# Gated expert values of a two-layer block made transposed, with the route's weights as tiles and a table that places the up products

## The edit

The up products hold a block of 128 gate or up weights stationary and stream the 128 tokens, so that gate and up come out with the hidden units on the partitions and the tokens along the columns. The gated values are then in the form that the down product takes as its stationary operand; HT and its copy are gone. The route's weight of a token now varies along the columns: VectorE spreads half_gate and comb over `weights` (each partition of a block of 128 belongs to one of its four experts, 32 units each, and the host lays the experts' columns out in that order), nine transposes (RT, in three steps) turn them, ScalarE copies them out, and a third VectorE operation (GW) multiplies. In the plan, RT and GW are steps, the tails stand ahead of the heads' stream, and the table UPS_BY_HEADS gives for each number of heads scored how many up products should have been placed by then; while fewer are, the ups come first.

```diff
@@ -76,6 +76,10 @@
 GW, SW = EG * DMOE, SH // SHG
 HIDDEN_WIDTH = [SW] + [GW] * NEG + [SW]
 SHARED = {0: 0, NM - 1: 1}
+EU = P // EG
+WEIGHT_GROUPS = [[0], [1, 2, 3, 4], [5, 6, 7, 8]]
+WEIGHT_SLOT = [0 if m in SHARED else m for m in range(NM)]
+WEIGHT_TURN = [0 if m in SHARED else 1 + (m - 1) // 4 for m in range(NM)]
 L1_BANKS = 5
 NPROBS = 2
 KEYS_BY_VECTOR, QUERIES_BY_VECTOR = {(0, 1)}, {0}
@@ -1154,6 +1158,9 @@
 PAIR_SCORES = 3
 
 
+UPS_BY_HEADS = (0, 1, 1, 2, 3, 3, 3, 3, 3, 4, 5, 5, 5, 6, 7, 8, 9)
+
+
 def layer1_plan():
 
 
@@ -1171,7 +1178,7 @@
     def mu(w):
         return 2 * KT * w * 4 / 2400
 
-    cost = {"KS": 2.6, "KR": 2.6, "Q": 1.75, "R": 0.3, "HT": 0.35, "SC": 1.1, "SA": 0.9, "TA": 0.45, "TB": 0.45, "PX": 7.8,
+    cost = {"KS": 2.6, "KR": 2.6, "Q": 1.75, "R": 0.3, "RT": 0.45, "SC": 1.1, "SA": 0.9, "TA": 0.45, "TB": 0.45, "PX": 7.8,
             "WV": 1.75, "WO": 1.75, "join": 0.9, "T": 0.9}
 
     def pe_cost(s):
@@ -1196,14 +1203,16 @@
         n = s[0]
         if n in ("KS", "KR"):
             return [("pool", ("W", s[1])), ("dve", ("T", s[2]))] + ([("pe", ("T", 1))] if s == ("KS", 0, 0) else [])
-        if n in ("Q", "R", "MU"):
-            return [("dve", ("T", NC - 1))] + ([("dve", ("route", 1))] if n == "MU" and s[1] not in SHARED else [])
+        if n in ("Q", "R"):
+            return [("dve", ("T", NC - 1))]
+        if n == "RT":
+            return [("dve", ("route", 0 if s[1] == 0 else 1))]
+        if n == "MU":
+            return [("dve", ("T", NC - 1)), ("pe", ("RT", WEIGHT_TURN[s[1]]) if s[1] else ("R", 0))]
         if n == "T":
             return [("dve", ("norm", s[1]))] + ([("dve", ("T", s[1] - 1))] if s[1] else [])
-        if n == "HT":
-            return [("dve", ("G", s[1]))]
         if n == "DN":
-            return [("act", ("HT", s[1]))]
+            return [("dve", ("GW", s[1]))]
         if n in ("SC", "SA"):
             g = s[1] // (HG // 2 if n == "SC" else HG)
             need = [("dve", ("QS", g)) if g in QUERIES_BY_VECTOR else ("sp", ("MQ", g))] + [("sp", ("MK", g, c)) for c in range(NC)]
@@ -1250,7 +1259,9 @@
         if (e, n) == ("act", "MU") and s[1] >= 1:
             return [("dve", ("G", s[1] - 1))]
         if (e, n) == ("dve", "G"):
-            return [("dve", ("route", 0 if s[1] in SHARED else 1))] + ([("pe", ("HT", s[1] - 2))] if s[1] >= 2 else [])
+            return [("pe", ("DN", s[1] - 2))] if s[1] >= 2 else []
+        if (e, n) == ("dve", "GW"):
+            return [("act", ("RT", WEIGHT_TURN[s[1]]))]
         if (e, n) == ("dve", "SA") and s[1] >= NPROBS:
             return [("pe", ("TA", s[1] - NPROBS))]
         if (e, n) == ("dve", "SC") and s[1] >= NPROBS:
@@ -1263,8 +1274,6 @@
             return [("pe", ("WV", s[1] - 1))]
         if (e, n) == ("dve", "WV") and s[1] >= 1:
             return [("pe", ("WO", s[1] - 1))]
-        if (e, n) == ("act", "HT") and s[1] >= 2:
-            return [("pe", ("DN", s[1] - 2))]
         if (e, n) == ("act", "W") and s[1] >= 1:
             return [("sp", ("load_wk", s[1]))]
         return []
@@ -1297,9 +1306,9 @@
         if n == "R":
             return [[("dve", s, 0.6, (0,)), ("act", s, 0.5, ()), ("dve", ("route", 0), 0.7, ()), ("dve", ("route", 1), 4.5, ())]]
         if n == "MU":
-            return [[("act", s, 0.5, ()), ("dve", ("G", s[1]), 1.5, (0, 1))]]
-        if n == "HT":
-            return [[("act", s, 0.45, (0,))]]
+            return [[("act", s, 0.5, ()), ("dve", ("G", s[1]), 1.05, (0, 1)), ("dve", ("GW", s[1]), 0.45, ())]]
+        if n == "RT":
+            return [[("act", s, 0.3 if s[1] == 0 else 0.6, (0,))]]
         if n in ("SC", "SA"):
             chain = [("dve", s, 0.7, ())]
             if n == "SA" and s[1] % 2 == 1:
@@ -1365,21 +1374,25 @@
     turns = [("T", 1)]
     first = join + [keys[0][0], keys[0][2], keys[0][1], ("Q", 0), keys[0][3], ("R", 0)]
     tails = [(n, g) for g in range(G1) for n in ("PX", "WV", "WO")]
-    ups, downs = [("MU", m) for m in range(NM)], [(n, m) for m in range(NM) for n in ("HT", "DN")]
+    ups, downs = [("MU", m) for m in range(NM)], [("DN", m) for m in range(NM)]
+    weight_turns = [("RT", n) for n in range(len(WEIGHT_GROUPS))]
 
     later = [s for g in range(1, G1) for s in keys[g][0:2] + [("Q", g)] + keys[g][2:]]
-    streams = [turns, first, wishes, tails, downs, later, ups]
+    streams = [turns, first, weight_turns, tails, wishes, downs, later, ups]
     now = 0.0
     NO_RING = ("SC", "SA", "DN", "join", "T")
     WIDE = ("KS", "KR", "MU", "PX", "WO")
     while any(streams):
         best = None
         settle(now)
-        for rank, stream in enumerate(streams):
+        heads_scored = sum(1 for x in orders.get("pe", []) if x[0] == "SA")
+        ahead = [ups] if ups and NM - len(ups) < UPS_BY_HEADS[heads_scored] else []
+        ranked = ahead + streams
+        for rank, stream in enumerate(ranked):
             if not stream:
                 continue
             s = stream[0]
-            if s[0] in ("MU",) and s[1] >= 2 and ("pe", ("HT", s[1] - 2)) not in done:
+            if s[0] == "MU" and s[1] >= 2 and ("pe", ("DN", s[1] - 2)) not in done:
                 continue
             if s[0] in ("KS", "KR") and s[1] >= 2 and ("pe", ("SA", (s[1] - 1) * HG - 1)) not in done:
                 continue
@@ -1451,9 +1464,9 @@
     q_rot = room.take([2, 2, NQ])
     q = room.take([H1, NQ])
     probs, probs_C = room.take([NPROBS, CH]), room.take([NPROBS, CH])
-    hidden, hiddenT = room.take([2, GW]), room.take([2, GW // P, NQ])
+    hidden, weights = room.take([2, GW // P, NQ]), room.take([NEG + 1, NQ])
     headT = room.take([HG * NQ])
-    tanh = room.take([GW])
+    tanh = room.take([GW // P, NQ])
     pT_tail = buf("pT_tail", [P, 2, TAIL_T, HG, NQ // 2])
     logits, expd, soft, comb = (room.take([n]) for n in (NE + 2, NE, NE, NE))
     small = Room(mask_bf)
@@ -1489,6 +1502,7 @@
     PLAN, USE = layer1_plan()
     MOVES = 2 * HG * 16
     COMBINES = 4
+    ROUTED = (5, 5 + 10 + 2 * TOPK)
     EARLY_ROWS, LATE_ROWS = slice(0, NQ // 2), slice(NQ // 2, NQ)
     Q_SUMS = [2 * sum(1 for n in range(g + 1) if n not in QUERIES_BY_VECTOR) for g in range(G1)]
 
@@ -1657,7 +1671,8 @@
                     wait_full(act, step)
                     if m >= 1:
                         act.wait_ge(gated_done, m)
-                    nc.scalar.activation(tanh[:, 0:w], place(step)[:, 0:w], ACT.Tanh, scale=0.5).then_inc(tanh_done, 1)
+                    nc.scalar.activation(tanh[:, 0:w // P, :], place(step)[:, 0:w].rearrange("p (b q) -> p b q", q=NQ),
+                                         ACT.Tanh, scale=0.5).then_inc(tanh_done, 1)
                 elif name == "E":
                     h = step[1]
                     act.wait_ge(combined, COMBINES * (h // 2) + 2)
@@ -1682,14 +1697,12 @@
                     if g >= 1:
                         wait_full(act, ("WV", g - 1))
                     nc.scalar.copy(mixed[:, 0, :], place(step, 0)).then_inc(read_out(step, 0), 1)
-                elif name == "HT":
-                    m = step[1]
+                elif name == "RT":
+                    turned_groups = WEIGHT_GROUPS[step[1]]
                     wait_full(act, step)
-                    if m >= 2:
-                        act.wait_ge(added, m - 1)
-                    nb = HIDDEN_WIDTH[m] // P
-                    nc.scalar.copy(hiddenT[:, m % 2, 0:nb, :], place(step)[:, 0:nb * NQ]
-                                   .rearrange("p (b q) -> p b q", q=NQ)).then_inc(read_out(step), 1)
+                    nc.scalar.copy(weights[:, turned_groups[0]:turned_groups[-1] + 1, :],
+                                   place(step)[:, 0:len(turned_groups) * NQ].rearrange("p (b q) -> p b q", q=NQ)
+                                   ).then_inc(read_out(step), 1)
 
         @block.vector
         def _(dve):
@@ -1730,6 +1744,8 @@
                     else:
                         route(nc.vector.scalar_tensor_tensor(comb[:], hit[:], top_w[:, k:k + 1], comb[:], ALU.mult,
                                                              ALU.add))
+                spread = weights[:, 1:NEG + 1, :].rearrange("p m (e u) -> p (m e) u", u=EU)
+                route(nc.vector.tensor_copy(spread, comb[:].unsqueeze(2).to_broadcast([NQ, NE, EU])))
 
             for step in PLAN["dve"]:
                 name = step[0]
@@ -1805,23 +1821,29 @@
                     m = step[1]
                     up = ("MU", m)
                     w = HIDDEN_WIDTH[m]
+                    nb = w // P
+
+                    def tile_of(part):
+                        return place(up, part)[:, 0:w].rearrange("p (b q) -> p b q", q=NQ)
+
                     dve.wait_ge(tanh_done, m + 1)
                     if m >= 2:
-                        wait_full(dve, ("HT", m - 2))
-                    nc.vector.scalar_tensor_tensor(hidden[:, m % 2, 0:w], tanh[:, 0:w], 1.0, place(up, 0)[:, 0:w], ALU.add,
-                                                   ALU.mult).then_inc(gated_done, 1)
```

(57 more changed lines are left out.)

## The program it belongs to

```python
def _L1_ffn_ref(hidden_states, gate_w, gate_up_proj, down_proj, shared_gate_w, shared_up_w, shared_down_w, shared_expert_gate_w):
...
    router_logits = x @ gate_w.T                                   # x [1024, 256], 32 experts
    routing_weights = jax.nn.softmax(router_logits.astype(jnp.float32), axis=-1)
    topk_w, topk_idx = jax.lax.top_k(routing_weights, TOP_K)       # 4
    topk_w = topk_w / (jnp.sum(topk_w, axis=-1, keepdims=True) + 1e-20)
    comb = jnp.zeros((T, NUM_EXPERTS), x.dtype).at[jnp.arange(T)[:, None], topk_idx].add(topk_w)
    sh = jax.nn.silu(x @ shared_gate_w.T) * (x @ shared_up_w.T)    # 512 wide
    out0 = jax.nn.sigmoid(x @ shared_expert_gate_w.T) * (sh @ shared_down_w.T)
    def body(acc, inp):
        gu_w, dn_w, w_e = inp
        gu = x @ gu_w.T
        gate, up = (gu[:, :D_MOE], gu[:, D_MOE:])                  # 96 wide each
        h = jax.nn.silu(gate) * up
        return (acc + w_e[:, None] * (h @ dn_w.T), None)
    out, _ = jax.lax.scan(body, out0, (gate_up_proj, down_proj, comb.T))
...
def reference(...):
    x = L0_attn_X                                                  # [1, 1024, 256], float32
    xn = _layernorm(x, axis=-1)
    x = x + _L0_attn_ref(xn, ...) + _L0_ffn_ref(xn, ...)
    xn = _layernorm(x, axis=-1)
    x = x + _L1_attn_ref(xn, ...) + _L1_ffn_ref(xn, ...)
    return x
```

## Where the time went without the edit

| | before |
|---|---|
| measured | 408.44 us (407.97 to 409.84) |
| the profiled execution | 408.57 us, span 406.7 us on the slowest core, granted TensorE clock 0.991 |
| TensorE matmul / VectorE / ScalarE / GpSimd busy | 373.9 / 252.4 / 188.0 / 58.5 us |
| TensorE busy in 240 to 407 us | 159.57 of 167.0 us |
| VectorE, ScalarE busy there | 87.04, 61.34 us |
| the last score product ends | about 361 us |
| up products that start behind it | 6 of 10 (at 363.5, 369.9, 383.9, 389.9, 393.7, 399.1 us) |
| last matmul ends, last sum ends | 404.1 us, 404.6 us |

### Profiler output for the unedited kernel

The page is one execution under the profiler, slowest core; times in us unless marked ns, Lnnn a source line. Parts: engine busy times, 40 slices in busy tenths (PEclk is TensorE's granted clock), DMA queues, the critical chain, the costliest instruction groups (busy, mean ns, idle before and its releaser), DMA issues. The chain is left out here.

```text
span 406.7 us, 6868 instructions; the slowest of 8 cores (402.1 to 406.7 us)
## 1 busy us (share of the span) xinstructions
PE 373.9 (92%) x2614; PEld 254.8 (63%) x2614; DVE 252.4 (62%) x532; ACT 188.0 (46%) x361; POOL 58.5 (14%) x48
## 2 busy tenths in 40 slices
PE   0397998999999999999998898999999998999996
PEld 0276887877545545545457684785665886576774
DVE  2949996788888777763027868984273545346152
ACT  1242671147757767756643361766232361332111
POOL 0334404420000000000002062470000130000000
PEclk9998998999999999999999999999999999999999
DMA  7914653300230220200913334635220243604161
GB/s 202 321 41 107 215 170 107 107 3 9 73 79 29 55 79 10 74 1 4 334 39 123 131 85 175 194 73 149 93 99 5 70 133 98 244 1 154 41 195 53
DMA packets 17433, 42.46 MB, mean 104 GB/s; under 512 B 4444, under 2 KB 7020, under 8 KB 17144
## 3 DMA queue, kind: packets, MB, share of 16 engines
q1 hardware_dynamic: 17400, 42.02, 33.4%
HBM read 33.09 MB, written 4.33 MB: 92 GB/s over the span
## 5 line engine op out<-in xcount | busy, mean ns | idle before, releaser
L878 DVE TENSOR_REDUCE b_maxes<-bank 128x2 f32<-128x1024 f32 (+2 forms) x96 | 87.0, 952 | 21.7 <-PE bank L933 13.9
L849 ACT ACTIVATE work<-bank 128x512 f32<-128x512 f32 x125 | 69.0, 596 | 40.0 <-PE bank L933 30.7
L1035 PE MATMUL bank<-work,v_all 128*32 128x512 f32 (+3 forms) x336 | 40.2, 495 | 0.0
L1910 POOL TENSOR_TENSOR d_wk_lo<-wk_raw,spare 128x1024 fp32r<-128x1024 f32 x4 | 9.7, 2426 | 153.0 <-DVE acc L270 135.6
L1946 PE MATMUL bank<-xT_hi,spare 128*128 128x512 f32 x64 | 26.3, 411 | 1.6 <-DVE xT_lo L1557 1.6
L1980 PE MATMUL bank<-work,xqT 128*128 128x384 f32 (+1 forms) x80 | 25.8, 468 | 0.2 <-DVEq L1896 0.2
L1011 PE MATMUL bank<-xT_hi,xT_lo 50*128 50x512 f32 (+3 forms) x120 | 25.6, 426 | 0.2 <-ACT work L849 0.2
L1834 DVE CUSTOM_DVE_ANT_0 work<-bank,work 128x512 f32<-128x512 f32 x24 | 16.3, 689 | 14.6 <-PE bank L2031 9.4
L1946 PE MATMUL bank<-xT_hi,d_wk_lo 128*128 128x512 f32 x64 | 25.2, 394 | 0.0
L1946 PE MATMUL bank<-xT_lo,spare 128*128 128x512 f32 x64 | 25.2, 393 | 0.0
L2047 PE MATMUL bank<-heads,acc 128*128 128x512 f32 (+3 forms) x64 | 24.1, 519 | 0.8 <-DVE d_pT_tail L1855 0.8
(11 more groups left out here) (209 smaller groups left out, 815.2 us busy)
## 6 DMA issues: line engine op xcount, KB each, us to landing
work<-in_gu SPq DMA_DIRECT2D x8, 768.0 KB, 5.8
work<-in_down SPq DMA_DIRECT2D x8, 384.0 KB, 4.3
wk_raw<-in_w_k SPq DMA_DIRECT2D x4, 512.0 KB, 4.8
work<-in_w_q SPq DMA_DIRECT2D x4, 512.0 KB, 8.6
work<-in_w_v SPq DMA_DIRECT2D x4, 512.0 KB, 3.8
work<-x SPq DMA_DIRECT2D x32, 64.0 KB, 2.0
work<-in_w_o SPq DMA_DIRECT2D x4, 512.0 KB, 4.6
v_all<-x SPq DMA_DIRECT2D x28, 64.0 KB, 2.0
```

The lines of the kernel that those rows point to most:

```text
L849: nc.scalar.activation(probs(head, n), bank[:, E_BANK + t % 3, :], ACT.Exp, scale=SCALE0).then_inc(exped, 1)
L878: last = nc.vector.tensor_reduce(maxes[:, p % 2, c, :, i], bank[:, first:first + 2, col:col + w], AX_X, ALU.max, negate=True)
L1035: last = nc.tensor.matmul(bank[32 * h:32 * h + 32, values_bank(g, c), first - c * CH:end - c * CH], v_all[:, j, g * GH + h, :], src, start ...
```

## Timing with the edit

The kernel now needs 1.1% more time.

The changed kernel takes 412.87 us (411.82 to 415.61), against 408.61 us for the kernel before beside it; ratio 1.0113, 95% interval 1.0076 to 1.015. The forecast was 405.8 us, with a range of 403.4 to 408.9: the kernel became slower, and the sign was wrong.

The account below looks back on a forecast made before the run. TensorE was taken to bound the second layer, busy 159.57 of the last 167.0 us. Terms summed to -3.6 us, net -2.6 us with 1 us exposed, giving 405.8 us, range 403.4 to 408.9.

Parts of the forecast that it names:

- the one on VectorE: Second layer's up steps: three VectorE operations of 384 elements replace one and four short ones, about equal time, off the chain.
- The sum for TensorE: Second layer: TensorE's work and waits, -3.2 - 2.2 + 1.0 + 0.8 = -3.6 us; net -2.6 us after 1 us exposed.
- -3.2 + 1.0 us: TensorE, second layer: transposes of gated values removed, about 3.2 us; nine weight transposes added at 0.11 us each, 1.0 us.
- Four waits for ScalarE's copy: Second product's waits for ScalarE's copy of the gated values' transposes, 2.2 us in all, would be gone.
- +0.8 us: Up products on TensorE: three times as many matmuls with 128 columns, 2.67 us against 2.58 per step, over ten steps.
- The tail: Kernel's end: sums into x_own end about 2.7 us behind the last output product; with last projections' copies, 1 us exposed.
- The rival named: End and heads' chain: copies and sums exposed, 4.1 us, early up products delaying heads 2.5 us; 411.5 us; slower 0.11.

## Review

### Why the prediction was wrong

**The main cause.** The step that failed is the one on VectorE: its three operations of an up step were taken to be "about the same time, and off the chain". For nine of ten steps that holds in the main: VectorE works 1.65 us on a step of 384 columns (three operations of 0.55 us) where it worked 1.54 us, and the down product waits 0.0 us for it. The first one is on the chain, by its place in the queues. VectorE's new operation, which multiplies the gated values with the route's weights, stands ahead of the first attention scores; it waits for a 0.26 us copy on ScalarE that stands behind a cast waiting 7.7 us for a load. When the cast is done, it releases the copy and, at the same time, GpSimd's subtraction. The operation then takes 2.50 us instead of 0.42. TensorE stands 4.6 us on the slowest core (2.4 to 4.7 over the cores), and on that core its granted clock is then 0.50 from 255.2 to 261.0 us, the 1.2 GHz level; the clock fell on six of the eight cores. With nothing changed but that copy ahead of the cast, the kernel took 407.04 us instead of 412.87: ratio to the kernel before 0.9944 instead of 1.0113. So 6.9 us hang on it by the ratios (give or take 1.8 us) and 5.8 us by the medians: the measured slowdown, 1.13% or 4.6 us, and more.

**Its two parts.** With the copy left behind the cast and only GpSimd's subtraction held until the operation was done, the operation took 0.42 us and the kernel 408.95 us. By the ratios, 4.2 of the 6.9 us belong to the collision with GpSimd, with the half clock that came with it, and 2.7 to the wait for the copy, with an uncertainty of 1.6 and 1.2 us (by the medians 3.9 and 1.9 us). Without the collision TensorE still stood 0.7 to 2.7 us, and its granted clock was 1.00 on all eight cores. In the kernel before, the same kind of wait, added alone, cost 0.5% (410.94 us). The Trainium skill, "SBUF — State Buffer", section "SBUF: two separate sides", says that a VectorE operation with two SBUF inputs and a GpSimd operation that reads SBUF exclude each other, and that the second is held until the first is done. The trace agrees: GpSimd started at 251.83 us and took 2.41 us, VectorE's operation started at 252.02 and was done 0.3 us behind it. The Trainium skill, "TensorE: Matmul & The Clock Gate", section "Part 1: The HAM clock gate", says that TensorE is at half rate by default and that activity lifts it. The trace agrees in kind: the same pair of score products took 2.08 us behind the stall and 1.03 us later, at granted clocks of 0.50 and 1.00.

**The sum for TensorE was right.** Nine transposes of the weights instead of 28 of the gated values were forecast at -3.2 + 1.0 us. Their busy time went from 4.7 to 1.5 us, but a record's duration (0.17 us of busy time for each) is more than its pace (0.11 us in the chain); at that pace the 19 fewer are 2.1 us, where 2.2 were forecast. Four waits for ScalarE's copy, 2.2 us, went to zero. The up products were forecast at +0.8 us; they went from 25.8 to 26.7 us busy, and a full step from 2.58 to 2.68 us. With that one copy ahead of the cast the kernel is 0.56% faster than before (0.31 to 0.8%), 2.3 us, where 2.6 were forecast. That agreement of a total is partly luck: 1.7 us of a wait at a PSUM bank and 0.7 us of the tail, both told below, were not in the forecast, and neither was a wait of 0.8 us for VectorE ahead of the product of probabilities and values that went away.

**The tail was right in kind and too small.** It was said that the sums into x_own would be partly exposed, 1 us, as down products would still stand there. With the table the down products are all done ahead of the last output product, and the time from the end of the last matmul to the end of the last operation grew from 0.5 to 2.2 us: 1.7 us. With the table at zero it is 0.5 us again, with a down product last, and yet the kernel gains nothing that can be measured (406.28 us against 407.04 us, both with the copy moved).

**A wait that was not forecast.** TensorE waits 1.7 us for a bank of the ring that VectorE reads out behind the routing, on every core, with the table and without. The routing chain is longer by the spreading of the weights (0.7 us), and behind it a 64x1 operation takes 2.28 us beside GpSimd. In the kernel before that operation took 0.16 us on every core and was done 0.3 us before GpSimd's subtraction started; the 0.7 us move it into the subtraction. That these two make the wait is read from the traces; no run took them away.

**The rival named was the wrong one.** The strongest way to a slower kernel was said to be a fully exposed tail of copies and sums (4.1 us) and the table, with early up products that hold back the heads (2.5 us). Of the tail 1.7 us came. With the table at zero and all else as in the change the kernel took 412.69 us (ratio 1.0087, 1.0052 to 1.0121, against 1.0076 to 1.015 with the table), level with the change; with the copy moved as well, 406.28 us (0.9948). The table moves nothing that can be measured. The ranks do: with the copy moved, no table and the heads ranked ahead of the tails as before, the kernel took 413.0 us. There TensorE waits 1.9 to 2.8 us ahead of the last group's scores for the keys' transfer, and on seven of eight cores the clock falls again. The kernel before has the same ranks and no such wait; it comes to those scores 4.4 us later. So in these runs the transposed layout pays with the new ranks and not with the old; what part of the 6 us each wait has was not taken apart.

**What the profile before could have told.** Its slowest core has ScalarE idle for 6.98 us ahead of the same cast, until 250.54 us, with a copy (L1691) queued behind it, and GpSimd's subtraction behind the cast already holds a VectorE operation with two inputs in SBUF:

```profile
250.54 1.05 ACT L1636 CAST spare<-wk_raw 128x1024 fp32r<-128x1024 f32 x1 [6.98 <-DMA wk_raw<-in_w_k]
251.49 0.37 ACT L1691 COPY work<-bank 128x256 f32<-128x256 f32 x1
251.67 2.42 POOL L1910 TENSOR_TENSOR d_wk_lo<-wk_raw,spare 128x1024 fp32r<-128x1024 f32 x1 [9.90 <-ACT spare L1636]
253.04 1.06 DVE L1842 TENSOR_TENSOR work<-work 64x1 f32<-64x1 f32 x1
```

The 64x1 operation takes 1.06 us and ends with the subtraction; elsewhere it takes 0.16 us. Neither made TensorE wait there; the copy was needed by a down product alone. The change lets VectorE wait for a copy in the same place, ahead of the scores. The forecast priced each engine's work and never asked what an in-order queue is standing behind.

### What to carry to other kernels

When a change adds an edge between engines, look in the profile before for the place of its producer in its queue and for what that queue is waiting at that time, a load above all: a short copy behind a blocked cast is as late as the load. In an order made by a model with fixed costs, check the few places where a load's landing is assumed. And an elementwise operation on VectorE with both inputs in SBUF should not be released by the same event as a GpSimd operation; holding GpSimd until VectorE's 0.42 us operation was done gave 4.2 us back here.

### What the runs showed of the hardware that was not expected

- A VectorE operation held by GpSimd does not show as waiting: its record is simply long. 128x256 took 2.43 to 2.51 us on all eight cores beside GpSimd's subtraction and 0.42 us alone.
- A very small operation is held nearly as long. A VectorE minimum of 64x1 elements took 2.28 us beside GpSimd's subtraction (from 274.32 us, GpSimd from 274.02 to 276.58 us) and 0.16 us elsewhere:

```profile
274.32 2.28 DVE L1864 TENSOR_TENSOR work<-work 64x1 f32<-64x1 f32 x1
276.63 0.15 DVE L1866 TENSOR_TENSOR work<-work 64x1 f32<-64x1 f32 x1
```

- A stall of TensorE costs more than its length where the clock falls: 4.59 us of standing were followed by 2.85 us lost at half clock. The length of the stall alone does not tell whether it falls. In the changed kernel a core that stood 2.4 us had a mean clock of 0.92 from 240 to 262 us and two that stood 2.9 us had 1.00; in the kernel before with the wait added a core that stood 2.0 us had 0.92, and with GpSimd held back one that stood 2.7 us had 1.00.
